# GpSimd waits for the landing of every four of its indirect gathers and scatters

### What is the reference?

```python
x = x + L0(gn(x))            # squeeze and mixture of experts: one scale per image and channel
xz = silu(in_proj_w @ gn(x) + in_proj_b)             # 256 -> 768 channels
x_ssm, res, gate = split(xz, 3)
xf = silu(depthwise_conv3(x_ssm) + dw_b)             # along the 1024 tokens
x_h = gather(xf, perm)                               # another order of tokens per head, 2 heads
dt, B, C = gather(split(dbc_w @ xf + dbc_b), perm)   # 1 + 8 + 8 rows per head; dt = softplus(dt)
h_t = exp(dt_t * A) * h_(t-1) + dt_t * B_t * x_t     # 8 states, 1024 steps
y_t = C_t . h_t + D * x_t
y = gather(y, inverse(perm))
y = y * silu(gate) + res
x = x + silu(out_proj_w @ y + out_proj_b)
```

### What does the change do?

After every second pair of scatters (four transfers), and after every fourth gather, GpSimd waits until all that it issued of that kind has landed. Nothing else differs. `hold` is a wait on a semaphore, followed by an increment of `pool_passed`.

```diff
@@ scatter(i, tiles)
                     for h in range(H):
                         k = h * NT + nt
                         pool.indirect_dma_start(
                             out=xt_d.ap(), out_offset=bass.IndirectOffsetOnAxis(ap=idx[:, k:k + 1], axis=0),
                             in_=v(stage, (nt * H + h) * ROW, (1, ROW)), in_offset=None).then_inc(rows_scattered, 16)
+                    if nt % 2:
+
+                        hold(rows_scattered, 256 * i + 32 * (nt + 1))
@@ gather(i, h)
                     pool.indirect_dma_start(
                         out=v(crow, k * NB * P, (1, NB * P)), out_offset=None, in_=yt_d.ap()[0:(h + 1) * N],
                         in_offset=bass.IndirectOffsetOnAxis(ap=idx[:, k:k + 1], axis=0)).then_inc(y_gathered[h], 16)
+                    if nt % 4 == 3:
+
+                        hold(y_gathered[h], 128 * i + 16 * (nt + 1))
```

### What does the profiler show before the change?

The page is one execution under the profiler, slowest core; times in us unless marked ns, Lnnn a source line. Parts: engine busy times, 40 slices in busy tenths (PEclk is TensorE's granted clock), DMA queues, the critical chain, the costliest instruction groups (busy, mean ns, idle before and its releaser), DMA issues.

```text
span 1210.1 us, 12752 instructions
## 1 busy us (share of the span) xinstructions
PE 868.2 (72%) x3988; PEld 551.4 (46%) x3988; DVE 622.3 (51%) x1184; ACT 548.9 (45%) x1055; POOL 364.8 (30%) x356
## 2 busy tenths in 40 slices
PE   1048849758893979758894879757895788759855
PEld 0034537534572447534572447523573346524542
DVE  6957068234860468234770378333780459334653
ACT  4725335235552465335452465335453356426541
POOL 0000602621346023620347033620336014640041
PEclk9559768868887989868897899868797899969887
DMA  8820361348033571348023571348023491347032
GB/s 340 334 85 1 103 128 61 114 127 173 37 114 108 140 148 58 112 132 209 2 81 133 135 161 57 113 132 183 28 71 129 119 192 48 112 142 139 4 117 89
DMA packets 112060, 142.61 MB, mean 118 GB/s; under 512 B 41705, under 2 KB 91122, under 8 KB 111986
## 3 DMA queue, kind: packets, MB, share of 16 engines
q1 hardware_dynamic: 99698, 105.91, 33.2%
q0 software_dynamic: 12288, 35.80, 9.1%
HBM read 89.12 MB, written 53.61 MB: 118 GB/s over the span
## 4 chain that ended last, share of the span: by engine, by line
PE 47%; issue 17%; DVE 14%; ACT 9%; another core or an unknown queue 9%; DMA 2%; POOL 0%; DVEq 0%; SPq 0%; ACTq 0%; POOLq 0%
PE pj L1167 16%; PE pj L1297 9%; PE st L1214 5%; ACT big L517 4%; PE tp L1190 3%; PE pj L1235 3%; DVE big L1009 3%; PE tp L1188 2%; PE tp L1287 2%; DVE xf L902 2%; PE pj L1245 2%; DVE hs L964 2%; PE sg L1198 1%; DVE xf L898 1%
## 5 line engine op out<-in xcount | busy, mean ns | idle before, releaser
L1167 PE MATMUL pj<-xb,wsc 128*128 128x512 f32 x768 | 403.6, 671 | 33.4 <-ACT gt L567 25.7
L1167 PEld LDWEIGHTS pj<-xb,wsc 128*128 128x128 f32 x768 | 157.8, 218 | 202.6 <-issue 168.5
L358 POOL TENSOR_SCALAR wsc<-inw,pcur 128x256 f32<-128x256 f32 x96 | 100.7, 1063 | 478.7 <-PE pj L1167 303.9
L401 POOL DMA_INDIRECT crow<-yt_scratch,idx x128 | 139.4, 1089 | 242.2 <-DMA yt_scratch<-rs 204.5
L1287 PE MATMUL tp<-cst,crow 128*128 128x128 f32 x256 | 47.8, 337 | 160.1 <-DVE gt L1043 93.5
L390 POOL DMA_INDIRECT xt_scratch<-stage,idx x128 | 124.5, 972 | 97.9 <-issue 67.3
L529 ACT COPY stage<-tp 128x256 f32<-128x256 f32 x128 | 47.8, 374 | 164.7 <-remote 71.3
L1043 DVE TENSOR_TENSOR gt<-tp,gt 128x512 f32<-128x512 f32 x64 | 42.1, 688 | 148.9 <-remote 70.7
L1287 PEld LDWEIGHTS tp<-cst,crow 128*128 128x128 f32 x256 | 36.4, 172 | 180.3 <-DVE gt L1043 98.3
L1297 PE MATMUL pj<-gt,outw 128*128 128x512 f32 x256 | 111.3, 593 | 0.5 <-DVE gt L1050 0.5
L910 DVE TENSOR_TENSOR stage<-stage,small 128x68 f32<-128x68 f32 x64 | 14.9, 233 | 165.7 <-ACT stage L530 95.0
(11 more groups left out here) (190 smaller groups left out, 1233.6 us busy)
## 6 DMA issues: line engine op xcount, KB each, us to landing
xb<-in_x SPq DMA_DIRECT2D x32, 1024.0 KB, 8.4
xp<-xt_scratch SPq DMA_DIRECT2D x8, 2048.0 KB, 10.3
crow<-cd_scratch SPq DMA_DIRECT2D x128, 128.0 KB, 8.3
yt_scratch<-rs SPq DMA_DIRECT2D x16, 1024.0 KB, 4.4
out<-xb SPq DMA_DIRECT2D x16, 1024.0 KB, 4.9
xp<-xt_scratch SPq DMA_DIRECT2D x8, 272.0 KB, 4.8
xt_scratch<-stage,idx POOLq DMA_INDIRECT x128
crow<-yt_scratch,idx POOLq DMA_INDIRECT x128
```

The source lines that it names most:

```text
L358: last = nc.gpsimd.tensor_scalar(v(wsc, (b * CT + ct) * 2 * C + slot * C, (1, C)), v(inw, ct * 3 * C + col, (1, C)), v(pcur, (par * NB + b ...
L401: pool.indirect_dma_start(out=v(crow, k * NB * P, (1, NB * P)), out_offset=None, in_=yt_d.ap()[0:(h + 1) * N], in_offset=bass.IndirectOffs ...
L1167: last = nc.tensor.matmul(o[:, :], v(wsc, (b * CT + ct) * 2 * C + slot * C + ot * P, (1, P)), x_view(par, b, ct, nt * HALF, HALF), start=( ...
```

### How long did it take before?

| | before |
|---|---|
| median of 3 runs | 1206.42 us (1205.59 to 1207.32) |
| the profiled execution's own time / its span | 1211.92 us / 1210.1 us |
| TensorE matmul busy | 868.2 us (72%) |
| VectorE busy | 622.3 us (51%) |
| ScalarE busy | 548.9 us (45%) |
| GpSimd busy | 364.8 us (30%) |
| GpSimd gathers (L401) | 128, 1089 ns each |
| GpSimd scatters (L390) | 128, 972 ns each |
| queue of the indirect transfers | 12288 packets, 35.80 MB, 9.1% of 16 engines |
| mean granted clock of TensorE | 0.835 |

### What was predicted before the run?

TensorE was taken to bound most of a round, but to hardly work in the stretch changed. Some 6 us gained in each of seven rounds gave 1206 - 42 = about 1165 us, range 1120 to 1212 us.

### Did it help?

The kernel now needs 5.5% less time.

| | before | after |
|---|---|---|
| median | 1206.87 us (4 runs, 1205.59 to 1209.29) | 1142.75 us (4 runs, 1131.97 to 1147.59) |
| ratio | | 0.9454, 95% interval 0.9385 to 0.9523 |
| profiled execution's own time / its span | 1211.92 / 1210.1 us | 1131.97 / 1130.1 us |
| idle time ended by an unknown releaser, all groups | 167.1 us | 1.6 us |
| mean granted clock of TensorE | 0.835 | 0.875 |

What follows compares the result with a forecast made beforehand.

Steps and rivals of the forecast that it cites:

- Where the lateness sits: In GpSimd's unbroken issues, ScalarE's last stage copy and VectorE's gating wait 21.9 us a round, nearly all on the chain.
- That open transfers cause it: Outstanding GpSimd transfers delay events to waiting engines; inferred from coincidence, the weakest step; otherwise time stays near 1206 us.
- That half of it would go: Half of a round's 21.9 us lateness goes, gaining the chain 11 us; taken as some 6 us in seven rounds.
- The price of a wait: Each added GpSimd wait costs about 1.3 us, the six from the first scatter on about 8 us a round.
- That the waits fit into slack: Before softplus: last scatter lands near 675, rows near 683, softplus starts at 695.26, leaving slack of about 12 us.
- The way to slower: Waits among queued traffic cost 4 us each, scatters end 24 us later, kernel takes 1240 us; slower had chance 0.18.

### Why was the prediction right, and where its steps were not?

**The main cause.** While GpSimd issues a long run of indirect transfers, 24 in each of seven rounds (in 30.2 us in the round looked at), with 0.30 us between two issues, TensorE's results reach ScalarE and VectorE many microseconds late. The change breaks the run every four transfers, and the late releases are gone: idle time with an unknown releaser fell from 167.1 to 1.6 us, TensorE works 37.18 of 43.5 us in that stretch instead of 12.72 of 31 us, and the kernel went from 1206.87 to 1142.75 us. With a break of 0.92 us and no wait for a landing in the same eight places it took 1091.11 us; with a break of 0.39 us there, 1196.35 us; with waits for the group before, which never stop GpSimd, 1210.35 us. So it is the break that brings the gain, and the wait for the landing takes part of it back: 51.6 us against the short piece of work.

**Where the lateness sits: right.** The prediction put it in the stretch where GpSimd issues without a pause and TensorE hardly works, and on the chain of work that ended last. The unknown releaser had 9% of that chain, about 109 us of the 1210.1 us span; the 167.1 us is the sum over all engines. It is TensorE's results that are late: every one of these waits stands before an instruction that needs a TensorE result. VectorE's signal to TensorE came at once. In the timeline before, TensorE's next transposes start 0.06 us after VectorE's gating ended (664.19 against 664.13 us), while the gating at 669.05 us had waited 4.91 us for transposes that TensorE's record ends at 652.48 us (start 651.36, 1.12 us long):

```profile
651.36 1.12 PE L1287 MATMUL tp<-cst,crow 128*128 128x128 f32 x4 [4.96 <-ACT stage L530]
...
664.19 1.12 PE L1287 MATMUL tp<-cst,crow 128*128 128x128 f32 x4 [11.71 <-DVE gt L1043]
```

**That open transfers cause it: not shown, and not ruled out.** The prediction laid the lateness to outstanding GpSimd transfers and called that its weakest step. What is ruled out is that they all have to land: with a break of 0.92 us the next issue began 1.87 us after the last, where a gather lands 2.7 to 2.8 us after its issue began, and this had all of the gain and more. The waits that never stopped GpSimd (1210.35 us) don't test it, as they allowed eight open transfers of a kind where about two are open at a time by estimate. By the same durations one is still open behind the break of 0.92 us, and one or two behind that of 0.39 us, which gained little. So the time without an issue and the number of open transfers changed together, and no run parts them. The prediction's other words, pauses in which the delayed events are delivered, fit either way.

**That half of it would go: too little.** The estimate took half of 21.9 us in a round, cut it to 6 us and summed to a gain of 42 us, with a forecast of 1165 us. All but 1.6 us of the lateness went, and the gain was 64.1 us, some 9 us in each of seven rounds. Two terms were off in opposite directions, the lateness that goes and the price of the waits; that the forecast came within 22 us of the measured time is in part luck.

**The price of a wait: mis-sized.** A wait was taken for 1.3 us, from a store that SyncE issued 1.6 us after the last scatter's issue ended. GpSimd's own stops are longer: it stood 2.42 to 2.76 us at each stop inside the long run where it otherwise has 0.30 us, so 2.1 to 2.5 us more. The long run grew from 30.2 us (635.29 to 665.47) to 43.2 us (597.59 to 640.74), by 13 us where 8 us was forecast; five stops make 11.3 us of it and longer issues the rest, and the sixth wait that the forecast counted, behind the last scatter, moved nothing, as SyncE's store waits for the same landing (1.62 us after the last issue ended in both kernels). The Trainium skill, page DMA: Bandwidth & Descriptors, section Anatomy of one DMA, SWDGE (gpsimd) path, fits one such transfer at about 2.0 us and its bytes over 436e3. For a gather of 128 KB or a scatter of 145 KB this is an estimate of 2.3 us, and the trace agrees roughly: 2.5 us for most scatters and 2.7 to 2.8 us for a gather, from the start of the issue.

**That the waits fit into slack: wrong once the lateness was gone.** The prediction gave the waits some 12 us of slack before softplus, the next step that needs the scattered rows, and took the landing of these rows for the bound. The slack was there only because TensorE was late; once it wasn't, each stop of GpSimd lay on the chain, which runs through GpSimd (12%) and DMA (24%) where it had 0% and 2%. VectorE now waits for softplus's rows in all seven rounds after the first, 88.7 us in all and 11.73 us in the round looked at, where it waited for them in none of these. But the chain goes through the landing of these rows in two of the seven rounds only, 4.9 and 5.0 us. In the other five it goes from the last scatter through SyncE's line, where the loads of the C rows and the output stores stand ahead of the load of the next images, and through that load, 15.8 to 18.3 us each time; TensorE waited 5.52 us for it in the round looked at. So the last scatter is the bound, as forecast, but more than softplus hangs on it. Two readings were rough too: the 695.26 us taken for softplus's start is a table load of ScalarE, while VectorE's first piece of softplus ran at 689.55 us; and the rows came 5.5 us behind the last landing in the kernel after (642.36 to 647.84 us), not 8 us. The landings are what the change left behind. With the waits after gathers alone the kernel took 1098.15 us, with those after scatters alone 1104.13 us, against 1142.75 us with both.

**The way to slower: didn't happen.** Waits of 4 us each were feared. The 50 stops that the profile names averaged 2.6 us, the longest 4.1 us.

**The clock.** The mean granted clock rose from 0.835 to 0.875, in the long stretch from 0.73 to 0.92, each a mix of the two levels of 1.2 and 2.4 GHz. TensorE was idle for most of that stretch before and works through it now. Its busy time fell by 26.3 us with the same number of matmuls. The prediction had no term for this; how much of the 64.1 us it makes wasn't measured by itself.

**What stays open.** Why the lateness arises, and whether the time between issues or the number of open transfers ends it, is not shown. A record of TensorE's end is modelled, so the runs don't tell whether the matmuls themselves or only their signals come late. The Trainium skill, page Perfetto Trace Analysis, section Tensor Engine Instruction, says that the reported end is computed and that the semaphore update is pushed once PSUM has acknowledged the write; no run here shows the moment between. The length of the unbroken run isn't the whole condition either: with the waits after gathers alone, 12 scatters without a break held nothing up, and with those after scatters alone 8 gathers and 4 scatters hardly did (8.3 us over the kernel), while with one break a round 8 gathers and 12 scatters behind it did (95.0 us in VectorE's gating, 76.2 us in ScalarE's residual). No run tried a break between 0.39 and 0.92 us, or fewer than eight such breaks but more than one.

### What carries over to other kernels?

When engines that wait for TensorE stand idle with no known releaser while GpSimd issues indirect transfers back to back, break the issues up; a break of about 0.9 us after every four was enough here, and one of 0.39 us wasn't. Prefer a short piece of GpSimd's own work as the break to a wait for the landing: a piece of 0.74 us that nobody needs gave 1091 us against 1143 us, and useful work could stand there, which no run tried. Judge by the time and not by the sum of idle time with an unknown releaser: 227.4 us of it went with 1210 us, 176.4 us with 1150 us and 167.1 us with 1207 us. After such a fix look at the chain again, since the slack that other engines had was made by the lateness that has just gone.

### What did the runs show of the hardware that was not expected?

- VectorE started at 669.05 us on transposes that TensorE's record ends at 652.48 us, while GpSimd issued indirect transfers every 1.27 us; the last late start of that round came 3.6 us after the last issue had ended.
- In that round of the kernel before, the late starts came at 645.23, 650.84, 656.45, 663.44 and 669.05 us, three of the four steps 5.61 us long and one 6.99 us, before copies, a residual and gatings alike.
- The landing of all four transfers isn't needed to end it; 0.6 us more between two issues, after every four, was enough.
- GpSimd's scaling of 128 x 640 numbers by a constant took 0.74 us, and of 128 x 1 numbers 0.20 us, while its scaling of 128 x 256 weights by a value of each partition took 1.06 us.
